# Attention: the mask is added on VectorE, the maximum is taken in SBUF, and V is made before the scores

### What is the reference?

```python
DEPTH, HEADS, DIM_HEAD, WINDOW = 2, 8, 64, 64
q = l2norm(q) * qs
k = l2norm(k) * ksc
q, k = rotary_xpos(q, k)
# local_attention: blocks of 64 queries against their own and the previous 64 keys
sim = jnp.einsum('bhwid,bhwjd->bhwij', bq * 8.0, bk)
mask = (i < j) | (i > j + WINDOW) | (j == -1)
sim = jnp.where(mask, -jnp.finfo(sim.dtype).max, sim)
attn = jax.nn.softmax(sim, axis=-1)
out = jnp.einsum('bhwij,bhwjd->bhwid', attn, bv)
```

### What was edited?

The mask matmul and its bfloat16 operands go. The scores are plain matmuls, and where a tile has no previous keys in its sequence, the quarter of pS that the mask hides is left as it is (in the first tile of a layer it is written once). VectorE adds the mask to the scores while it takes them out of PSUM into P, takes the maximum of P in SBUF, and multiplies it by minus the inverse length of q; the product, `nb`, is the `bias` of the exponential. pS is free for the next scores when the mask has been added. TensorE waits for what the scores need, then makes V, then the scores.

```diff
-        identb = sb("identb", [128, 128], BF16)
         maskf = sb("maskf", [128, 2, 128])
-        maskb = sb("maskb", [128, 2, 4, 128], BF16)
...
+        nb = [fsb(f"nb{k}", [128, 2, HP]) for k in range(2)]
...
+                def scores_free(t):
+                    pe.wait_ge(A["qkT_copied"], A0["qkT_copied"] + t + 1)
+                    if not below(t, 1):
+                        pe.wait_ge(A["masked"], A0["masked"] + t)
+
                 def sims(n, j):
...
-                    if not below(t, 1):
-                        pe.wait_ge(A["less_max"], A0["less_max"] + t)
-                    for par in range(2):
-                        nc.tensor.matmul(pS[:, par, :, :].rearrange("p h k -> p (h k)"), identb[:],
-                                         maskb[:, pos, :, :].rearrange("p h k -> p (h k)"), start=True, stop=False,
-                                         skip_group_check=True)
...
-                        if pos:
+                        if pos or below(t, 1):
+                            keys = prev if pos else cur
...
-                        n, k = tile_at(i, j, 2)
-                        if at(n):
-                            sims(n, k)
+                        n2, k2 = tile_at(i, j, 2)
+                        if at(n2):
+                            scores_free(XB * i + j + 2)
                         n, k = tile_at(i, j, 4)
                         if at(n):
                             v_rows(n, k)
+                        if at(n2):
+                            sims(n2, k2)
...
                             mm = nc.scalar.activation(P[j][:, a, :], P[j][:, a, :], ACT.Exp, scale=rn[j][:, h:h + 1],
+                                                      bias=nb[j % 2][:, par, hp:hp + 1],
                                                       accum_out=psums[j % 2][:, a:a + 1])
...
-            nc.vector.tensor_copy(identb[:], ident[:])
-            nc.vector.tensor_copy(maskb[:], maskf[:].unsqueeze(2).to_broadcast([128, 2, 4, 128]))
...
                 def less_max(t, j):
                     dve.wait_ge(A["scores"], A0["scores"] + t + 1)
-                    nc.vector.tensor_reduce(mx[:], pS[:].rearrange("p c h k -> p (c h) k"), AX.X, ALU.max).then_inc(A["maxima"], 1)
-                    dve.wait_ge(A["maxima"], A0["maxima"] + t + 1)
                     if not below(t, XB):
                         dve.wait_ge(A["p_turned"], A0["p_turned"] + t - XB + 1)
                     nc.vector.tensor_tensor(P[j][:], pS[:].rearrange("p c h k -> p (c h) k"),
-                                            mx[:].unsqueeze(2).to_broadcast([128, HEADS, 128]), ALU.subtract
-                                            ).then_inc(A["less_max"], 1)
+                                            maskf[:, j % 2].unsqueeze(1).to_broadcast([128, HEADS, 128]), ALU.add
+                                            ).then_inc(A["masked"], 1)
+                    dve.wait_ge(A["masked"], A0["masked"] + t + 1)
+                    nc.vector.tensor_reduce(mx[:], P[j][:], AX.X, ALU.max).then_inc(A["maxima"], 1)
+                    dve.wait_ge(A["maxima"], A0["maxima"] + t + 1)
+                    dve.wait_ge(A["inverse_length"], A0["inverse_length"] + t + 1)
+                    if not below(t, 2):
+                        dve.wait_ge(A["exps"], A0["exps"] + t - 1)
+                    nc.vector.scalar_tensor_tensor(out=nb[j % 2][:], in0=mx[:].rearrange("p (c h) -> p c h", c=2), scalar=-1.0,
+                                                   in1=rn[j][:, 0:HEADS].rearrange("p (h c) -> p c h", c=2),
+                                                   op0=ALU.mult, op1=ALU.mult).then_inc(A["less_max"], 1)
```

More of the change, by code:

```diff
@@ L229, in build @@
             length_factors factor_logs log_summed inverse_length qk_rotated k_unit qk_turned qkT_copied
-            scores maxima less_max exps sums_inverse p_normalised p_turned pT_copied v_copied mixed o_copied""".split()}
+            scores masked maxima less_max exps sums_inverse p_normalised p_turned pT_copied v_copied mixed o_copied""".split()}
         ATT_PER_LAYER |= {n: PAIRS for n in "projected x_updated".split()}
@@ L719, in turn_qk @@
                     mm.then_inc(A["qk_turned"], 1)
+                def scores_free(t):
+                    pe.wait_ge(A["qkT_copied"], A0["qkT_copied"] + t + 1)
+                    if not below(t, 1):
+                        pe.wait_ge(A["masked"], A0["masked"] + t)
                 def sims(n, j):
                     t, pos = XB * n + j, j % 2
-                    pe.wait_ge(A["qkT_copied"], A0["qkT_copied"] + t + 1)
                     cur, prev = qkT[j % 2], qkT[(j + 1) % 2]
-                    if not below(t, 1):
-                        pe.wait_ge(A["less_max"], A0["less_max"] + t)
-                    for par in range(2):
-                        nc.tensor.matmul(pS[:, par, :, :].rearrange("p h k -> p (h k)"), identb[:],
-                                         maskb[:, pos, :, :].rearrange("p h k -> p (h k)"), start=True, stop=False,
-                                         skip_group_check=True)
                     for hp in range(HP):
@@ L735, in sims @@
                             nc.tensor.matmul(pS[0:64, par, hp, 0:64], cur[r, 0, hp, 0:64], cur[r, 1, hp, 0:64],
-                                             start=False, stop=True, skip_group_check=True)
+                                             start=True, stop=True)
                             mm = nc.tensor.matmul(pS[64:128, par, hp, :], cur[r, 0, hp, 64:128], cur[r, 1, hp, :],
-                                                  start=False, stop=True, skip_group_check=True)
-                        if pos:
+                                                  start=True, stop=True)
+                        if pos or below(t, 1):
+                            keys = prev if pos else cur
                             for par in range(2):
                                 r = slice(64 * par, 64 * par + 64)
-                                mm = nc.tensor.matmul(pS[0:64, par, hp, 64:128], cur[r, 0, hp, 0:64], prev[r, 1, hp, 64:128],
-                                                      start=False, stop=True, skip_group_check=True)
+                                mm = nc.tensor.matmul(pS[0:64, par, hp, 64:128], cur[r, 0, hp, 0:64], keys[r, 1, hp, 64:128],
+                                                      start=True, stop=True)
                     mm.then_inc(A["scores"], 1)
@@ L801, in step @@
                         if isinstance(i, int) and i == PAIRS - 1 and j == XB - 1:
-                            pe.wait_ge(A["less_max"], A0["less_max"] + TILES)
+                            pe.wait_ge(A["masked"], A0["masked"] + TILES)
                             up(l, 0, 1)
-                        n, k = tile_at(i, j, 2)
-                        if at(n):
-                            sims(n, k)
+                        n2, k2 = tile_at(i, j, 2)
+                        if at(n2):
+                            scores_free(XB * i + j + 2)
                         n, k = tile_at(i, j, 4)
```

### What did one profiled run look like?

The page is one execution under the profiler, slowest core; times in us unless marked ns, Lnnn a source line. Parts: engine busy times, 40 slices in busy tenths (PEclk is TensorE's granted clock), DMA queues, the critical chain, the costliest instruction groups (busy, mean ns, idle before and its releaser), DMA issues. The chain is left out here.

```text
span 1348.5 us, 23819 instructions
## 1 busy us (share of the span) xinstructions
PE 1204.0 (89%) x8130; PEld 653.2 (48%) x8216; DVE 1098.3 (81%) x1212; ACT 896.1 (66%) x2170; POOL 717.4 (53%) x399
## 2 busy tenths in 40 slices
PE   5989898989898978589999999898799999998996
PEld 2544444444444434146666666433466666665332
DVE  2798999999999999389999998344899999993455
ACT  2857575757576664158988988632588988886325
POOL 1686868676767777156556665100566666551000
PEclk8899898989898989699999999999899999998999
DMA  6330303031212120121000000000011000000002
GB/s 178 116 111 25 129 17 120 31 102 44 89 48 78 50 75 0 34 63 25 23 23 23 23 24 18 1 8 0 24 25 25 23 23 23 19 14 9 0 0 63
DMA packets 41722, 58.27 MB, mean 43 GB/s; under 512 B 7386, under 2 KB 28612, under 8 KB 41668
## 3 DMA queue, kind: packets, MB, share of 16 engines
q1 hardware_dynamic: 41668, 57.57, 14.4%
HBM read 40.51 MB, written 2.36 MB: 32 GB/s over the span
## 5 line engine op out<-in xcount | busy, mean ns | idle before, releaser
L1605 POOL TENSOR_TENSOR hb<-hb,csb 128x1024 f32<-128x1024 f32 x128 | 301.1, 2359 | 132.9 <-DVE hb L1255 132.6
L1255 DVE TENSOR_TENSOR_SCAN hb<-dA,pB 128x1024 f32<-128x1024 f32 x128 | 290.7, 2283 | 8.0 <-PE pB L533 2.0
L552 PE MATMUL pY<-hb,ident 128*128 128x512 f32 x512 | 251.3, 615 | 5.3 <-POOL hb L1605 5.3
L1650 POOL TENSOR_TENSOR P<-P,rs 128x1024 f32<-128x1024 f32 x64 | 121.4, 1897 | 216.7 <-DVE rs L1425 216.7
L1637 POOL TENSOR_TENSOR qk<-t 128x1024 f32<-128x1024 f32 x64 | 155.2, 2425 | 131.2 <-DVE t L1384 131.2
L961 ACT ACTIVATE dA<-delta,nA 128x510 f32<-128x510 f32 x256 | 168.1, 711 | 68.8 <-DVE hb L1255 44.8
L1111 ACT ACTIVATE P<-P,rn 128x128 f32<-128x128 f32 x512 | 198.2, 395 | 2.6 <-DVE P L1417 2.6
L693 PE MATMUL pA<-wqkv,hT 128*128 128x512 f32 x256 | 128.2, 625 | 25.6 <-ACT qk_sq L1071 18.8
L552 PEld LDWEIGHTS pY<-hb,ident 128*128 128x128 f32 x512 | 99.1, 198 | 93.9 <-issue 74.7
L1246 DVE TENSOR_TENSOR pB<-du,pB 128x1024 f32<-128x1024 f32 x96 | 116.6, 1214 | 13.4 <-PE pB L536 9.2
L1111 ACT ACTIVATION_READ_ACCUMULATOR P<-P,rn 128x1 f32 x512 | 99.3, 194 | 0.0
(11 more groups left out here) (160 smaller groups left out, 2517.8 us busy)
## 6 DMA issues: line engine op xcount, KB each, us to landing
csb<-c_rows SPq DMA_DIRECT2D x64, 512.0 KB, 3.8
Vm<-V SPq DMA_DIRECT2D x64, 128.0 KB, 2.3
hT<-xT SPq DMA_DIRECT2D x64, 64.0 KB, 1.8
xin<-in_L_attn_x SPq DMA_DIRECT2D x8, 256.0 KB, 2.9
x0T<-xT SPq DMA_DIRECT2D x2, 1024.0 KB, 11.8
out<-fout SPq DMA_DIRECT2D x8, 256.0 KB, 2.3
wqkv<-in_L_ffn_wqkv SPq DMA_DIRECT2D x2, 768.0 KB
w1f<-in_L_ffn_w SPq DMA_DIRECT2D x2, 341.0 KB
```

The lines of the kernel that those rows point to most:

```text
L552: mm = nc.tensor.matmul(pY[:, q // NG, :], ident[:], hb[HB[q]][:, k, :], start=False, stop=(q % NG == NG - 1 and k == 1), skip_group_check ...
L1255: nc.vector.tensor_tensor_scan(hb[HB[q]][:].rearrange("p k t -> p (k t)"), dA[q % NDA][:].rearrange("p k s t -> p (k s t)"), pB[:, q % 2]. ...
L1605: nc.gpsimd.tensor_tensor(hb[HB[q]][:], hb[HB[q]][:], csb[:, q % NG], ALU.mult).then_inc(hc_done, 1)
L1650: nc.gpsimd.tensor_tensor(P[j][:], P[j][:], rs[j % 2][:].unsqueeze(2).to_broadcast([128, HEADS, 128]), ALU.mult).then_inc(A["p_normalised" ...
```

### What were the times without the change?

| | |
|---|---|
| time, median of 3 runs | 1347.62 us (1346.88 to 1348.23) |
| the profiled execution's own time | 1350.58 us |
| its span | 1348.5 us |
| TensorE (PE) busy | 1204.0 us, 89% |
| VectorE (DVE) busy | 1098.3 us, 81% |
| ScalarE (ACT) busy | 896.1 us, 66% |
| GpSimd (POOL) busy | 717.4 us, 53% |
| scores less maximum (L1417), all 64 tiles | 78.4 us, mean 1225 ns |
| maximum out of PSUM (L1413), all 64 tiles | 77.8 us, mean 1215 ns |
| rotation parts added on GpSimd (L1637), all 64 tiles | 155.2 us, mean 2425 ns |
| scores' mask matmuls (L729), one | about 0.38 us |

### What was expected?

VectorE's own chain was taken to set the pace. A blocked product less what later instructions give back made 0.9 us a tile, 57 us for 64 tiles, less about 4 us: 1400 us, 3.9% slower, range 1382 to 1414 us.

### Did it help?

New time over old: 1.095, so slower.

The changed kernel takes 1474.64 us (median of 4 runs, 1471.9 to 1480.28) against 1347.47 us before: the ratio is 1.095, 95% interval 1.092 to 1.098. It is 127 us slower, 2.0 us for each of the 64 tiles; the forecast was 1400 us.

What follows compares the result with a forecast made beforehand.

Steps and rivals of the forecast that it cites:

- 57 us for a blocked product less 4: Attention tiles: net 0.9 us a tile, 57 us for 64 tiles, less about 4 us for slack, vanished additions and set-up copies.
- VectorE's chain alone sets the pace: Attention stages: waits charged to other engines on VectorE are close to nil, so its own chain sets the pace.
- some blocked additions of logarithms would vanish: VectorE's additions of logarithms: some blocked ones should go, part of the about 4 us taken off.
- the new product would be blocked about 1.65 us behind GpSimd's sum: VectorE's product of maxima and inverse lengths waits about 1.65 us for GpSimd's 2.43 us rotation sum, then works 0.17 us.
- the clamp of the squared lengths and the small product after it would give most of 0.93 us back: Later on VectorE, the clamp and next product find GpSimd idle and give back 0.42 and 0.51 us a tile.
- making V before the scores only fills a gap: TensorE's order in each tile: V ahead of the scores only fills a gap; no time was charged.
- the two big passes over the scores cost the same: VectorE's two passes over 1,024 elements: the add stays 1.23 us, the maximum costs over SBUF what it cost over PSUM.
- TensorE loses 0.38 us a tile for the mask: TensorE drops the mask matmul that opens each tile's scores, about 0.38 us.
- 24 us if TensorE set the pace: Rival: TensorE sets the pace, product unblocked; 0.38 us a tile, 24 us, come off, about 1323 us; chance of faster 0.06.

### Why was the prediction wrong?

It said slower, 1400 us, by 57 us for a blocked product less 4. The kernel was slower by 127 us, at 1474.64. The main cause is that the change lengthened the chain of work that VectorE and ScalarE do for each tile, in three places, and made of it one serial loop: the new product of maximum and inverse length, blocked behind GpSimd, which was forecast (54 us with the mask add, measured without the other two); a bias operand that makes each exponential 0.09 us longer, which was not (45 us); and V ahead of the scores, priced at nothing (22 us). The main cause of what the forecast missed is the bias operand. Two runs show its size from both sides. With the bias operand taken out of the changed kernel and nothing else of the change undone, the time fell from 1474.6 to 1413.1 us; with a column of zeros added as bias to the kernel before and nothing else, it rose from 1347.3 to 1392.4 us.

- That VectorE's chain alone sets the pace, so that ScalarE and TensorE would only gain slack and some blocked additions of logarithms would vanish. This is the step that failed, and with it the bias operand was put at nothing. VectorE was indeed busy for 48.4 of 50 us before. But ScalarE's logarithms, which VectorE needs once a tile, came only 0.03 to 0.4 us ahead of their use in three of four steady tiles, and in the fourth they were 0.35 us late already: the trace before had 14 such waits in 64 tiles. Eight exponentials stand in front of the logarithms in ScalarE's order. A bias from SBUF made each exponential take 481 ns instead of 395 in the mean, and in a row one starts every 0.48 us instead of 0.39, 0.7 us for eight. After that VectorE waited for the logarithms 52 times, 39.8 us in all instead of 6.9, and its addition of them came after GpSimd had begun its 1.9 us normalisation and was blocked until that ended: 1037 ns in the mean for 16 elements, 443 before. With the bias operand taken out there were 14 waits again, 8.9 us. The Trainium skill, ScalarE: Activation LUTs, section What ACT_TABLE_LOAD costs, says that each operand given as a pointer to a [128,1] column adds about 93 ns to an instruction of ScalarE. The trace agrees: 86 ns in the means, about 0.09 us from start to start.
- That the new product would be blocked about 1.65 us behind GpSimd's sum, and that the clamp of the squared lengths and the small product after it would give most of 0.93 us back: right in its mechanism, and smaller on both sides than forecast. With the old order of TensorE and without the bias operand, what is left of the change took 1401.3 us, 53.7 us more than before, where 57 less 4 was forecast. The new product took 1479 ns in the mean there, where 1.82 us was forecast, and the clamp went from 543 to 175 ns and the product behind it from 552 to 204, 0.72 us given back: a net of 0.76 us a tile, 49 us, for the 57 forecast. The additions of logarithms took 4 us less. The remaining 9 us or so of the 53.7 are not in these rows, and their cause stays open; that the two totals agree within 1 us is partly luck. In the changed kernel itself the product is blocked for less (790 ns), since the loop brings it later, but it sits in the loop: with the product replaced by a reduction that isn't blocked, the time fell by 55.5 us to 1419.1 us. The Trainium skill, SBUF — State Buffer, section Who interferes with whom, says that a VectorE instruction with two inputs in SBUF and a GpSimd instruction that reads SBUF contend for a shared read interface, that whichever has it keeps it for its whole instruction, and that a reduction on this chip never contends. The trace agrees: the blocked instructions ended with GpSimd's in each timeline read, and the reduction over one element took 161 ns. The clamp was blocked too in the kernel before (0.59 us where it takes 0.17 alone), though it has one input.
- That making V before the scores only fills a gap: wrong. V of every fourth tile needs the layer norm's logarithm, which ScalarE makes after its exponentials, and the scores now stood behind V. The mask add waited 28.7 us for the scores, 26.8 us of it in 12 waits of 1.5 to 2.5 us. Undone alone it gave 16 us back (1458.4 us); done alone to the kernel before it cost 22 us (1369.8 us).
- That the two big passes over the scores cost the same: right, 1216 and 1220 ns stand against 1225 and 1215.
- That TensorE loses 0.38 us a tile for the mask, worth nothing in the forecast and 24 us if TensorE set the pace. In the changed kernel TensorE didn't set it: its busy time in a 50 us stretch fell from 49.3 to 39.5 us while the kernel became slower. But the kernel before makes two mask matmuls a tile and not one (its trace has 128 of their weight loads), and where both matmuls are recorded the second starts 0.22 us after the first, so the 24 us were reckoned on half of them. What the mask matmuls alone cost the kernel before was not measured.

The parts measured by themselves are 54 us for the mask add, the maximum in SBUF and the product, without bias and without the new order, 45 us for the operand and 22 us for the order, 121 us together of 127. Undone in the changed kernel they don't add up: product 55.5, operand 61.5, order 16 us are 133 us, and the mask add and the maximum remain. The parts lie in one loop, where to shorten one lets another be blocked for longer: without the bias operand the product went from 790 to 1330 ns, while the mask add's wait for the scores fell from 28.7 to 11.3 us with the new order still in.

### What carries over to other kernels?

That the busiest engine is hardly idle says only that the others are seldom late, not by how little. Before work is added to an engine that looks to have room (ScalarE was idle for 14% of a middle stretch here), look up by how much its results lead the instructions that wait for them: here that was 0.03 to 0.4 us in three steady tiles of four and less than nothing in the fourth, and 0.7 us more a tile cost 45 us. A tiny instruction with both inputs in SBUF lasted here until GpSimd's instruction that it met had ended (a product of 128 x 8 took up to 1.9 us, and 0.17 us when it met none), so its place in the order mattered more than its size; and a work item moved ahead of a critical one brings its own waits along, also those that it has in one tile of four only.

### What did the runs show of the hardware that was not expected?

A bias column in SBUF makes a 128 x 128 exponential with a scale column and an accumulator take 0.48 us instead of 0.39, whether it is a product made just before or a fixed column of zeros.

TensorE's clock also fell in a long wait. Five stretches of the changed kernel around one wait of TensorE for the layer norm's logarithm (length, busy us by engine, granted clock):

```profile
708.00:712.00 4.00, 4.00 (x26) 2.45 (x23) 3.93 (x4) 2.75 (x5) 4.00 (x3) 1.00 0.00 0
712.00:717.00 5.00, 0.74 (x7) 0.50 (x5) 4.68 (x9) 4.54 (x18) 0.54 (x2) 0.94 0.00 0
717.00:719.00 2.00, 1.90 (x2) 0.50 (x2) 0.77 (x1) 2.00 (x4) 2.00 (x2) 0.50 0.00 0
719.00:723.00 4.00, 4.00 (x82) 3.68 (x81) 1.81 (x2) 0.13 (x1) 3.12 (x2) 0.50 0.05 16
724.00:729.00 5.00, 5.00 (x14) 2.21 (x13) 4.68 (x8) 4.95 (x18) 0.00 (x0) 1.00 0.23 52
```

TensorE was busy 0.74 of 5 us, and then worked at half clock, 1.2 GHz, for about 6 us before it was back at 2.4. V and the scores, for which VectorE was waiting, fell into the slow part: the timeline has V's matmuls at 717.10, after 4.36 us of idleness.

```profile
717.10 2.04 PE L704 MATMUL pV<-wqkv,hT 128*128 128x512 f32 x2 [4.36 <-ACT lr L1056]
...
721.15 1.22 DVE L1414 TENSOR_TENSOR P<-pS,maskf 128x1024 f32<-128x1024 f32 x1 [2.37 <-PE pS L740]
```

The same matmuls took 1.10 us at 704.74, at full clock. Over 600 to 1350 us the mean granted clock was 0.92, against 0.98 before. How much of the 16 us that the old order gave back is the wait and how much the slow clock behind it was not measured apart.
